# Attention scores as three fp32r products of split operands, in an attention and mixture-of-experts layer

**Profiler page.** The page is one execution under the profiler, slowest core; times in us unless marked ns, Lnnn a source line. Parts: engine busy times, 40 slices in busy tenths (PEclk is TensorE's granted clock), DMA queues, the critical chain, the costliest instruction groups (busy, mean ns, idle before and its releaser), DMA issues.

```text
span 346.2 us, 8797 instructions
## 1 busy us (share of the span) xinstructions
PE 332.5 (96%) x2320; PEld 297.1 (86%) x2321; DVE 255.9 (74%) x774; ACT 198.0 (57%) x512; POOL 172.5 (50%) x310
## 2 busy tenths in 40 slices
PE   6989999999999999999999999999989999999993
PEld 6878899998998998989989999988768888888883
DVE  2586877878889878888798787874686666676356
ACT  3354755767759658668586574576223555555320
POOL 6332032375665755756557524336730565656641
PEclk9999999999999999999999999999999999999999
DMA  6990614517347165173371551301422322322176
GB/s 202 305 297 6 193 34 157 184 69 237 101 138 227 45 197 181 54 235 96 139 216 54 172 166 41 113 0 34 136 78 53 85 80 81 89 84 76 47 269 224
DMA packets 45612, 44.98 MB, mean 130 GB/s; under 512 B 3088, under 2 KB 40096, under 8 KB 45584
## 3 DMA queue, kind: packets, MB, share of 16 engines
q1 hardware_dynamic: 43312, 39.97, 37.3%
q0 software_dynamic: 2272, 4.67, 4.1%
HBM read 36.87 MB, written 7.76 MB: 129 GB/s over the span
## 4 chain that ended last, share of the span: by engine, by line
PE 84%; DVE 7%; issue 3%; POOL 2%; ACT 2%; DMA 1%; DVEq 0%; POOLq 0%; ACTq 0%
PE ps_o L1171 25%; PE ps_s L1135 23%; PE ps_s L1422 5%; PE ps_s L1392 3%; PE ps_s L1394 3%; PE ps_s L1393 3%; PE ps_q L1126 2%; PE ps_s L1407 2%; PE ps_s L1239 2%; PE ps_o L1185 2%; PE ps_q L1215 2%; PE ps_q L1148 2%; DVE probs_t_all L790 2%; PE ps_s L1221 1%; PE ps_s L1223 1%
## 5 line engine op out<-in xcount | busy, mean ns | idle before, releaser
L1171 PE MATMUL ps_o<-ctx_rows_all,probs_t_all 128*128 128x129 f32 (+1 forms) x832 | 100.3, 274 | 0.0
L1171 PEld LDWEIGHTS ps_o<-ctx_rows_all,probs_t_all 128*128 128x128 f32 (+1 forms) x832 | 98.1, 191 | 1.6
L1135 PE MATMUL ps_s<-q_t,ctx_raw 128*128 128x256 f32 x384 | 95.4, 380 | 0.4 <-DVE probs_t_all L790 0.4
L1135 PEld LDWEIGHTS ps_s<-q_t,ctx_raw 128*128 128x128 f32 x384 | 68.4, 190 | 7.6 <-issue 0.6
L573 ACT ACTIVATE probs_t_all<-probs_t_all 128x512 f32<-128x512 f32 x96 | 59.2, 623 | 2.9 <-DVE probs_t_all L790 2.9
L790 DVE TENSOR_TENSOR probs_t_all<-ps_s,less_max 128x512 f32<-128x512 f32 x96 | 58.7, 675 | 0.0
L530 POOL DMA_INDIRECT token_y<-y_sorted,numbers x39 | 37.7, 967 | 35.6 <-DVE y_sorted L1071 18.9
L482 POOL DMA_INDIRECT sorted_x<-xs,row_new x32 | 33.1, 1035 | 40.5 <-DVE row_new L859 34.6
L760 DVE TENSOR_TENSOR tops<-ps_s,tops 128x512 f32<-128x512 f32 x64 | 43.8, 685 | 3.9 <-PE ps_s L1135 1.6
L722 ACT ACTIVATE ctx_raw<-ps_s 128x256 f32<-128x256 f32 x39 | 15.0, 384 | 29.0 <-PE ps_s L1394 29.0
L584 ACT ACTIVATE spread_max<-ident,neg_max 128x128 fp32r<-128x128 f32 x32 | 11.1, 394 | 35.0 <-DVE neg_max L780 35.0
(11 more groups left out here) (170 smaller groups left out, 654.0 us busy)
## 6 DMA issues: line engine op xcount, KB each, us to landing
ctx_raw<-ctx_t SPq DMA_DIRECT2D x16, 800.5 KB, 6.0
ctx_rows_all<-ctx_n SPq DMA_DIRECT2D x16, 768.0 KB
x_sorted<-sorted_x SPq DMA_DIRECT2D x39, 64.5 KB
w_raw<-expert_gu SPq DMA_DIRECT2D x8, 256.0 KB, 4.2
probs_t_all<-token_y SPq DMA_DIRECT2D x4, 512.0 KB, 4.9
out<-X SPq DMA_DIRECT2D x7, 256.0 KB, 2.4
X<-x SPq DMA_DIRECT2D x1, 1536.0 KB, 9.1
token_y<-y_sorted,numbers POOLq DMA_INDIRECT x39, 2.2
```

Source lines behind the costliest of these rows:

```text
L1135: last = pe.matmul(ps_s[:, c * T * 128:(c + 1) * T * 128], ctx_raw[par][:, c * 128:(c + 1) * 128], q_t[par][:, :], start=True, stop=True)
L1171: last = pe.matmul(ps_o[:, t * A:(t + 1) * A], probs_t[par][0:n, c, t, :], ctx_rows[par][0:n, c, :], start=(c == 0), stop=(c == KC - 1))
```

**Starting point.**

| what | value |
|---|---|
| median of three runs | 347.44 us (347.04 to 347.61) |
| profiled execution: time, span | 348.02 us, 346.2 us |
| granted TensorE clock, mean | 0.999 |
| busy: TensorE, its weight loads | 332.5 us (96%), 297.1 us (86%) |
| busy: VectorE, ScalarE, GpSimd | 255.9, 198.0, 172.5 us (74%, 57%, 50%) |
| chain that ended last | TensorE 84%, VectorE 7% |
| score blocks (L1135) on TensorE | 95.4 us, 384 records (two per float32 block) |

**Computes.**

```python
# 16 batches; x: 16 x 256 x 128, ctx_1024: 16 x 1601 x 128, 8 experts of width 256
x = x + tanh(g_xattn[0]) * attention(ctx_1024, ctx_1024, layernorm(x))   # one head, softmax over 1601 keys
x = x + tanh(g_ffn[0]) * ffn(layernorm(x))

def attention(k, v, q):
    kp, vp, qp = k @ Wk.T, v @ Wv.T + bv, q @ Wq.T + bq
    return softmax(qp @ kp.T / sqrt(128)) @ vp @ Wo.T + bo

def ffn(x):      # each token goes to the expert of its top logit, and through a shared expert
    score = sigmoid(max(x @ router_w.T))
    return expert[argmax](x * score) + (silu(x @ shared_gate) * (x @ shared_up)) @ shared_down
```

**Modification.** Blocks 0 to 7 of the scores of batches 1 to 15 are computed as hi*hi + hi*lo + lo*hi in fp32r. ScalarE copies the context columns to ctx_hi in two pieces of four blocks and the query to q_hi; GpSimd subtracts to get ctx_lo, VectorE to get q_lo. Blocks 8 to 12 stay float32 and read ctx_raw and q_t. In ScalarE's order two exponentials move behind the copies. In SyncE's order the rows of a batch are now issued behind the transposed context of the next batch.

```diff
+        ctx_hi = sb("ctx_hi", [128, SPLIT * 128], F32R)
+        ctx_lo = sb("ctx_lo", [128, SPLIT * 128], F32R)
+        q_hi = sb("q_hi", [128, T * 128], F32R)
+        q_lo = sb("q_lo", [128, T * 128], F32R)
...
                 sp.dma_start(ctx_raw[par][:, 0:NK], ctx_t[b]).then_inc(ctx_t_in[par], 16)
 
+                if type(b) is not int or b > 2:
+                    load_rows_next(b - 1, 1 - par)
+
+            def load_rows_next(b, par):
                 wait(sp, "pv_done", b - 1)
                 settle(sp)
                 load_rows(b, par)
...
+            def split_context_low(b, par, h):
+                cols = slice(h * PIECE * 128, (h + 1) * PIECE * 128)
+                wait(pool, "ctx_hi_ready", 2 * (b - 1) + h + 1)
+                settle(pool)
+                pool.tensor_tensor(ctx_lo[:, cols], ctx_raw[par][:, cols], ctx_hi[:, cols].bitcast(F32),
+                                   ALU.subtract).then_inc(S["ctx_lo_ready"], 1)
...
                 if has(-3):
                     keep_xn2_lo(b - 3)
+                if has(1):
+                    split_context_low(b + 1, 1 - par, 0)
+                    split_context_low(b + 1, 1 - par, 1)
                 if has(-4):
                     scatter(b - 4, par)
...
             def keep_query(b, par):
                 wait(act, "query_done", b + 1)
-                wait(act, "scores_done", PARTS * (b - 1))
+                if type(b) is not int or b > 0:
+                    keep_query_hi(b)
                 act.activation(q_t[par][:, :], ps_small, ACT.Identity, bias=c_qk[:, 0:1]).then_inc(S["q_ready"], 1)
+
+            def keep_query_hi(b):
+                wait(act, "scores_done", PARTS * (b - 1) + SPLIT // 2)
+                act.activation(q_hi[:, :], ps_small, ACT.Identity, bias=c_qk[:, 0:1]).then_inc(S["q_hi_ready"], 1)
+
+            def split_context_high(b, half, par, h):
+                cols = slice(h * PIECE * 128, (h + 1) * PIECE * 128)
+                wait(act, ctx_t_in[par], 16 * half + 16)
+                wait(act, "scores_done", PARTS * (b - 1) + (h + 1) * PIECE // 2)
+                settle(act)
+                act.activation(ctx_hi[:, cols], ctx_raw[par][:, cols], ACT.Copy).then_inc(S["ctx_hi_ready"], 1)
...
                 if has(-2):
                     divide_o(b - 2)
+                if has(1):
+                    split_context_high(b + 1, half + par, 1 - par, 0)
+                if has(-2):
+                    keep_o(b - 2)
+                if has(1):
+                    split_context_high(b + 1, half + par, 1 - par, 1)
+                    keep_xn_t(b + 1)
                 if has(-1):
                     exponential(b - 1, 1 - par, 2)
-                if has(-2):
-                    keep_o(b - 2)
-                if has(-1):
                     exponential(b - 1, 1 - par, 3)
-                if has(1):
-                    keep_xn_t(b + 1)
                 if has(-1):
                     exponential(b - 1, 1 - par, 4)
...
+            def keep_query_lo(b, par):
+                wait(dve, "q_ready", b + 1)
+                wait(dve, "q_hi_ready", b)
+                wait(dve, "scores_done", PARTS * (b - 1) + SPLIT // 2)
+                settle(dve)
+                dve.tensor_tensor(q_lo[:, :], q_t[par][:, :], q_hi[:, :].bitcast(F32), ALU.subtract).then_inc(S["q_lo_ready"], 1)
...
+                if has(1):
+                    keep_query_lo(b + 1, 1 - par)
                 if has(3):
                     statistics(b + 3, 1 - par)
...
+                block = ps_s[:, c * T * 128:(c + 1) * T * 128]
+                cols = slice(c * 128, (c + 1) * 128)
+                if c < SPLIT and not starting(b):
...
+                    pe.matmul(block, ctx_hi[:, cols], q_hi[:, :], start=True, stop=False)
+                    pe.matmul(block, ctx_hi[:, cols], q_lo[:, :], start=False, stop=False)
+                    last = pe.matmul(block, ctx_lo[:, cols], q_hi[:, :], start=False, stop=True)
+                else:
+                    last = pe.matmul(block, ctx_raw[par][:, cols], q_t[par][:, :], start=True, stop=True)
```

More of the change, by code:

```diff
@@ L27, in flamingo_layer @@
     PARTS = PAIRS + 1
+    SPLIT = 8
+    PIECE = SPLIT // 2
     STEPS = PAIRS + 2
@@ L185, in flamingo_layer @@
                  "scores_done tops_kept max_step max_turned neg_max_ready diag_ready spread_done less_max_ready less_done exp_done "
-                 "stats_part stats_ready veps_ready rstd_ready shift_part shift_ready xn_ready xt_done xt_ready "
+                 "stats_part stats_ready veps_ready rstd_ready shift_part shift_ready xn_ready xt_done xt_ready ctx_hi_ready ctx_lo_ready q_hi_ready q_lo_ready "
                  "query_done q_ready pv_done o_ready o_turned o_t_ready proj_done "
@@ L314, in _ @@
                 load_context(b, b % 2)
+            load_rows_next(B - 1, 1)
             sp.wait_ge(S["pv_done"], B)
@@ L1134, in scores @@
                     wait(pe, "less_done", PARTS * (b - 1) + c // 2 + 2)
-                last = pe.matmul(ps_s[:, c * T * 128:(c + 1) * T * 128], ctx_raw[par][:, c * 128:(c + 1) * 128], q_t[par][:, :],
-                                 start=True, stop=True)
+                block = ps_s[:, c * T * 128:(c + 1) * T * 128]
+                cols = slice(c * 128, (c + 1) * 128)
+                if c < SPLIT and not starting(b):
+                    if c == 0:
+                        wait(pe, "q_hi_ready", b)
+                        wait(pe, "q_lo_ready", b)
+                    if c % PIECE == 0:
+                        wait(pe, "ctx_hi_ready", 2 * (b - 1) + c // PIECE + 1)
+                        wait(pe, "ctx_lo_ready", 2 * (b - 1) + c // PIECE + 1)
+                    pe.matmul(block, ctx_hi[:, cols], q_hi[:, :], start=True, stop=False)
[3 more added lines that the diff above has]
+                    last = pe.matmul(block, ctx_raw[par][:, cols], q_t[par][:, :], start=True, stop=True)
                 if c % 2 == 1:
```

**Estimate beforehand.** TensorE, without gaps, was taken to bound the batch loop, with ScalarE's later q_t now delaying it: 1.73 us of copies less 0.77 us of gaps, about 0.85 us over fifteen batches, 347.4 + 12.8 = 360 us, range 352 to 368.

**Effect.** The edit cost 4.2% of the run time.

The changed kernel takes 361.94 us (median of four runs from 360.37 to 363.37) against 347.46 us for the kernel before (four runs); the ratio is 1.0418, 95% interval 1.0367 to 1.0469. It is slower by 14.5 us. The profiled execution took 362.81 us with a span of 361.0 us; the mean granted TensorE clock was 0.995.

A forecast was written before the change was run, and what follows sets the result against it.

The forecast's parts named there:

- the wait (last score block on q_t): TensorE may not issue the last score block before the query is kept, so its saving turns into a wait there.
- no slack: At the last score block: issued at 139.09, just after q_t ends at 138.89, so any later q_t delays it.
- the path behind it is unchanged: After the last score block the order of weighing, maximum, spread, less-max copy and next subtractions stays as before.
- 0.85 us a batch: Lengthening of each batch: 0.96 us left on ScalarE after its gaps, a little less where instructions overlap.
- 1.73 us of added copies: ScalarE's added work a batch ahead of q_t: two 128x512 context copies at 0.626 us, a second query copy at 0.47 us.
- 0.77 us of gaps: ScalarE's idle time before o_t, xn_t and q_t, 0.27, 0.26 and 0.24 us, said to absorb part of the copies.
- the two exponentials that change places: On ScalarE, two exponentials formerly ahead of the xn_t copy now stand between it and q_t; no size given.
- TensorE's saving: Eight score blocks as fp32r products save about 0.9 us of TensorE a batch.
- the estimated 0.36 us: TensorE's time for the three fp32r products of 256 columns that replace one float32 score block, 0.12 us a record.
- 0.47 us: TensorE's time for one float32 score block, from four blocks, eight records, in 1.89 us.
- every context copy finds its load landed: On ScalarE: the earlier context loads land before the copies need them, so no wait was counted.
- the small ones: VectorE's extra query subtraction falls into its wait for the less-max copy; GpSimd has room for its two.

**Why the prediction was right, and which steps of it were not.**

**The outcome.** The forecast was 360 us (352 to 368), slower; measured were 361.94 us against 347.46 us. The main cause is ScalarE's new order: two exponentials that stood ahead of the copy of the transposed tokens (xn_t) now stand between it and the kept query (q_t), with a second query copy (q_hi) behind them and ahead of q_t, and TensorE may not issue the last score block before q_t is kept. From the start of xn_t to the end of q_t ScalarE takes 2.76 us instead of 1.70 us, and TensorE waits there 0.77 us in a step, 10.7 us in 14 steps. In the kernel before, moving those two exponentials and nothing else cost 9.0 us (355.31 against 346.31 us). In the changed kernel, moving two exponentials behind the query copies brought it from 361.94 to 353.14 us, with no work taken away, and the wait to 0.16 us.

**Right: where the time goes.** The prediction named the wait (last score block on q_t), saw that it had no slack before, and that the path behind it is unchanged: from the last block to the end of the less-max copy (ScalarE's copy of the maxima that VectorE subtracts) it is 5.15 us before (125.23 to 130.38) and 5.17 us after (121.24 to 126.41). Its 0.85 us a batch compares with 0.81 us for one batch read from the trace (14.67 against 13.86 us) and 0.94 us on average over steps 3 to 14.

**Wrong: what fills the sum.** The 0.85 us were built from 1.73 us of added copies less 0.77 us of gaps; the two exponentials that change places were named, but no time was put on them. (The gaps were also counted short: in the kernel before ScalarE waits another 0.18 us for VectorE, ahead of the exponential at 131.55 us.) The two context copies, 1.26 us of it, cost next to nothing in a steady step of the new order (14.67 us a batch with and without them): they fill time in which ScalarE would wait for TensorE's transposes. Without them the kernel still took 359.83 us, xn_t to q_t was still 2.76 us, and gaps of 0.53 and 0.90 us opened in their places. What lengthens the chain is what stands behind xn_t, and the right sum is from there: two exponentials and one query copy more, 0.52 + 0.52 + 0.35 us by the distance of their starts, less the 0.24 us that ScalarE used to wait there for the query product, about 1.15 us; 1.06 us were measured. The Trainium skill (ScalarE: Activation LUTs, section "What ACT_TABLE_LOAD costs") says that back-to-back activations overlap by about 93 ns. This trace agrees: three exponentials of 0.62 us take 1.66 us together, so each start is 0.52 us behind the one before and 0.10 us overlaps. Of the 1.06 us 0.81 us reach the batch: xn_t starts 0.20 us sooner after the last score block than before (11.76 against 11.96 us), and the next last block follows the end of q_t after 0.15 instead of 0.20 us. That the prediction's 0.85 us a batch lie so near is chance, and the total is so in part: of the 14.8 us by which the span grew, twelve steps of 0.81 us are 9.7 us; the rest is 5.6 us of steps 1 and 2 and 1.6 us where the hardware loop turns back, which the sum did not hold, less 2.1 us elsewhere.

**Mis-sized: TensorE's saving.** Said was 0.9 us a batch; it is 0.56 us. Three fp32r products do take the estimated 0.36 us (starts 0.12 us apart), but a float32 block costs 0.43 us, not 0.47 us: the time of a run of records holds the last one's end. None of it is a net gain. With the float32 products back and all else kept the kernel took 364.78 us, so the products are worth about 3 us in the total, which is not clear of the noise, and 0.14 us in a steady batch (14.81 against 14.67 us). The trace of the change shows where the rest goes: TensorE's weight load for the transpose of the next tokens stands idle for 0.45 us until VectorE's routing step, so the query product starts 12.44 us after the last score block, only 0.12 us sooner than before (12.56 us). With the context copies left out and the old order the kernel still took 352.25 us against 346.31 us. There the query product is as early (12.44 us), but q_hi is kept ahead of q_t, q_t ends 14.00 us after the last block instead of 13.66 us, and a steady batch takes 14.14 instead of 13.86 us. So in a steady batch the second copy of the query takes back more than the products bring; q_t ahead of q_hi was not tried. The Trainium skill (Perfetto Trace Analysis, section "Identifying the Most-Contended Engine") says that matmul busy time is no good measure of how close TensorE is to its roofline. Here busy time was no guide to the worth of a cut either: TensorE was 96% busy before, and 0.56 us a batch, 8.4 us in fifteen, brought no more than those 3 us.

**Wrong: that every context copy finds its load landed.** In step 1 it does not. The copies of batch 2's context waited 2.84 us for the load, which landed 10.13 us after its issue among the first loads; TensorE then sat 2.47 us at the query product, and its clock fell behind that. Steps 1 and 2 lost 5.6 us together; with the context copies left out from batch 2 on they lost 2.2 us. In later steps the loads are in time, and the new load order alone changed nothing (346.83 against 347.24 us).

**Not foreseen: the loop's edge.** Where the hardware loop of steps 5 to 12 turns back, a batch takes about 0.5 us more (15.17 against 14.67 us); before, both were 13.86 us. With the float32 products back it stayed (15.54 against 14.81 us), with the order alone it was 0.08 us. So the products are not needed for it; the waits that were added at TensorE's first score block are a suspect that was not tried, and the cause stays open.

**Right: the small ones.** VectorE's subtraction for q_lo ran at 125.30 us, while VectorE waited for the less-max copy, and its subtraction of the maxima from the last block started at 126.47 us, 0.06 us behind the end of that copy; q_lo delays nothing there. GpSimd's two subtractions take 2.51 us a step and end at 134.50 us, over 7 us ahead of their use; only at the start of step 1 did TensorE wait for them once, 1.6 us.

**What to carry to other kernels.**

When work is put into an in-order engine, do not only add it up: look at what it displaces, and measure from the last point where that engine waits for another (here the copy of the transposed tokens) to the result that the busiest engine waits for. Here 1.26 us of work ahead of such a point was free, and of 1.06 us added behind it 0.81 us reached every batch. ScalarE at 61% busy held up TensorE at 92%, and the remedy is first the order: the result that another engine waits for goes ahead of work that is needed later.

**What the hardware showed that was not expected.**

TensorE's clock fell in step 1 of the changed kernel. The stretches of its timeline (stretch, us, then busy time of TensorE, weight loads, VectorE, ScalarE, GpSimd, granted clock, DMA share, GB/s):

```profile
28.00:30.00 2.00, 0.27 (x1) 0.27 (x2) 0.42 (x1) 1.74 (x4) 0.93 (x1) 1.00 0.00 0
30.00:32.00 2.00, 1.64 (x6) 0.81 (x5) 0.33 (x1) 2.00 (x6) 2.00 (x3) 0.71 0.01 4
32.00:34.00 2.00, 1.89 (x7) 1.63 (x8) 0.94 (x3) 1.25 (x3) 0.86 (x2) 0.50 0.00 0
34.00:36.00 2.00, 2.00 (x19) 2.00 (x18) 0.20 (x1) 0.00 (x0) 0.15 (x1) 0.94 0.84 227
```

Behind the wait for the load the granted clock went from 1.00 to 0.50, the 1.2 GHz level, and was back near full by 36 us; the 16 weighing records in this time took 2.55 us, and 1.95 us in a later step. In the kernel before the clock stayed at 1.00 from 26 to 36 us. So in this execution one late load cost its wait and some slow work behind it; the waits of 0.77 us in the later steps did not lower the clock (1.00 from 40 to 220 us). Not every run has the fall to this extent: two of the four had a mean granted clock of 0.995 and took 362.81 and 363.37 us, the other two 1.000 and took 361.08 and 360.37 us.
